# Tiles innermost in the transformed inputs and output banks of a Winograd convolution, x as sorted columns, logits off TensorE

## The edit

In `Vs`, `E`, `T1`, `T2`, `TA`, `TB` and the output banks the index of the tile is now innermost (56 columns of 7 tiles, not 7 rows of 56), so that a shift by one column is a shift by 7 elements and every matmul reads and writes one flat run. The host hands x over twice: as columns of 16 values (a chunk's 28 rows and 2 halo rows are 30; each column holds the rows of the chunk and its halo sorted by their place in the tile, so that each tap is a run of 7), and in the flat order in which the output is made and stored. Each chunk has a halo of its own and its zero row comes with the load. The combines over both channel halves become one instruction. The logits' dot product is two VectorE operations and an all-reduce over partitions on GpSimd; the exponential is taken in four parts of 32 partitions. The loops over epochs are unrolled. The order of the groups stays.

```diff
+HALO = CR + 2
+PIECE = HALO * W
...
-        Xs = sb("X", [P, 2 * CT * (HP - 1) + 1, W], F32)
-        X = [[Xs[:, i * (HP - 1):i * (HP - 1) + HP, :] for i in range(CT * b, CT * b + CT)] for b in range(2)]
+        X = sb("X", [P, 2, CH, CT, PIECE], F32)
...
+        FIRST_IN_COLUMN = (0, 22, 8, 15, 1, 23)
+
+        def column(b, chunk, c):
+            return X[:, b, chunk, c, :].rearrange("p (w i) -> p w i", i=HALO)
+
         def rows(b, chunk, i):
-            r = CR * chunk + i
-            return [X[b][c][:, r:r + M * (TR - 1) + 1:M, :] for c in range(CT)]
+            first = FIRST_IN_COLUMN[i]
+            return X[:, b, chunk, :, :].rearrange("p c (w i) -> p (c w) i", i=HALO)[:, :, first:first + TR]
...
         def v_in(j, part, c, kx):
             first, last = COLS[kx]
-            return tile_rows(Vs[:, j, part, c, :])[:, :, first + kx - 1:last + kx - 1]
+            return Vs[:, j, part, c, TR * (first + kx - 1):TR * (last + kx - 1)]
...
                         for a, b in ((0, 0), (0, 1), (1, 0)):
-                            mm = pe.matmul(tile_rows(bank(k, o))[:, :, first:last], Us[:, j, a, c, o, kx, :],
+                            mm = pe.matmul(bank(k, o)[:, TR * first:TR * last], Us[:, j, a, c, o, kx, :],
                                            v_in(j, b, c, kx), start=(at < 2 and i == 0),
...
-                if more:
-                    logits_mm(n + 1)
...
             def combine(dst, a, scale, d):
-                for c in range(CT):
-                    ins = dve.scalar_tensor_tensor(out=dst[c], in0=a[c], scalar=scale, in1=d[c],
-                                                   op0=ALU.mult, op1=ALU.add)
-                return ins
+                return dve.scalar_tensor_tensor(out=dst, in0=a, scalar=scale, in1=d, op0=ALU.mult, op1=ALU.add)
...
+                step(dve.tensor_scalar(weighed, attw[:, 0, :], pooled[:, 0:1], None, ALU.mult))
+                dve.scalar_tensor_tensor(out=weighed, in0=attw[:, 1, :], scalar=pooled[:, 1:2], in1=weighed,
+                                         op0=ALU.mult, op1=ALU.add).then_inc(weighed_ready, 1)
...
             def norm(n, b, chunk, c):
-                act.wait_ge(pooled_ready, n + 1)
-                y = X[b][c][:, 1 + CR * chunk:1 + CR * (chunk + 1), :]
+                act.wait_ge(shift_set, n + 1)
+                y = column(b, chunk, c)[:, :, 1 - chunk:HALO - chunk]
...
-                act.activation(ex[:, :], pS[:, 2 * CT:2 * CT + 1], ACT.Exp, bias=nattb[:, 0:1],
-                               scale=-1.0).then_inc(exp_ready, 1)
+                for k in range(K):
+                    own_rows = slice(CI * k, CI * (k + 1))
+                    ins = act.activation(ex[own_rows, :], logit[own_rows, k:k + 1], ACT.Exp, bias=nattb[own_rows, 0:1],
+                                         scale=-1.0)
+                ins.then_inc(exp_ready, 1)
...
+            def weigh(n):
+                pool.wait_ge(weighed_ready, n + 1)
+                pool.partition_all_reduce(logit, weighed, P, bass.bass_isa.ReduceOp.add).then_inc(logits, 1)
```

More of the change, by code:

```diff
@@ L43 @@
 F16 = mybir.dt.float16
+I8 = mybir.dt.int8
 I32 = mybir.dt.int32
@@ L64 @@
 E_FIRST = [
[4 rows of a table removed]
-]
-E_NEXT = [
[4 rows of a table removed]
[3 rows of a table added]
+]
+E_LATER = [
[3 rows of a table added]
 ]
-E_ORDER = (E_FIRST, E_NEXT)
+E_ORDER = (E_FIRST, E_LATER)
 V_LO_FIRST = [
-    (0, 3), (0, 4), (0, 2), (0, 1), (0, 0), (0, 5), (1, 2), (1, 1),
-    (1, 3), (1, 0), (1, 5), (1, 4),
-]
-V_LO_NEXT = [
-    (0, 1), (0, 3), (0, 2), (0, 4), (0, 5), (0, 0), (1, 1), (1, 2),
-    (1, 3), (1, 5), (1, 0), (1, 4),
+    (0, 3), (0, 4), (0, 2), (0, 1), (0, 0), (0, 5), (1, 2), (1, 1), (1, 3), (1, 0), (1, 5), (1, 4)
+]
+V_LO_LATER = [
+    (0, 1), (0, 3), (0, 2), (0, 4), (0, 5), (0, 0), (1, 1), (1, 2), (1, 3), (1, 5), (1, 0), (1, 4)
@@ L85 @@
 ]
-V_LO = (V_LO_FIRST, V_LO_NEXT)
+V_LO = (V_LO_FIRST, V_LO_LATER)
 U_LO_FIRST = [
-    (0, 2), (0, 1), (1, 1), (1, 2), (1, 3), (0, 3), (0, 5), (0, 0),
-    (1, 4), (0, 4), (1, 5), (1, 0),
-]
-U_LO_NEXT = [
-    (0, 1), (0, 2), (1, 1), (1, 2), (1, 3), (0, 3), (1, 4), (1, 0),
-    (0, 0), (0, 4), (1, 5), (0, 5),
+    (0, 2), (0, 1), (1, 1), (1, 2), (1, 3), (0, 3), (0, 5), (0, 0), (1, 4), (0, 4), (1, 5), (1, 0)
+]
+U_LO_LATER = [
+    (0, 1), (0, 2), (1, 1), (1, 2), (1, 3), (0, 3), (1, 4), (1, 0), (0, 0), (0, 4), (1, 5), (0, 5)
@@ L94 @@
 ]
-U_LO = (U_LO_FIRST, U_LO_NEXT)
+U_LO = (U_LO_FIRST, U_LO_LATER)
 V_HI_FIRST = [
-    (0, 4), (0, 3), (0, 1), (0, 2), (1, 1), (0, 0), (0, 5), (1, 2),
-    (1, 3), (1, 0), (1, 4), (1, 5),
-]
-V_HI_NEXT = [
-    (0, 1), (0, 3), (0, 2), (0, 4), (0, 0), (0, 5), (1, 2), (1, 1),
-    (1, 3), (1, 5), (1, 0), (1, 4),
+    (0, 4), (0, 3), (0, 1), (0, 2), (1, 1), (0, 0), (0, 5), (1, 2), (1, 3), (1, 0), (1, 4), (1, 5)
+]
+V_HI_LATER = [
+    (0, 1), (0, 3), (0, 2), (0, 4), (0, 0), (0, 5), (1, 2), (1, 1), (1, 3), (1, 5), (1, 0), (1, 4)
@@ L121 @@
[L121 to L125, removed]
-]
-SUMS = [(0, 0), (0, 1), (1, 0), (1, 1)]
-SHIFTS = [c for chunk, c in SUMS if chunk == 0]
+    (0, 2), (0, 1), (1, 1), (1, 5), (1, 2), (1, 3), (1, 4), (0, 3), (0, 5), (0, 0), (0, 4), (1, 0)
+]
@@ new lines @@
+U_HI_LATER = [
+    (0, 1), (0, 2), (1, 1), (0, 0), (1, 3), (1, 2), (1, 0), (1, 4), (0, 3), (0, 5), (1, 5), (0, 4)
+]
+U_HI = (U_HI_FIRST, U_HI_LATER)
+TAKES_ACT_LATER = [
+    (0, 1), (0, 0), (1, 0), (1, 1), (2, 0), (2, 1), (3, 0), (3, 1), (6, 0), (6, 1), (7, 0), (7, 1), (8, 0),
+    (8, 1), (9, 0), (9, 1)
+]
+TAKES_ACT = (TAKES_ACT_LATER,)
+TAKES_DVE_LATER = [
+    ("other", 2, 0), ("other", 3, 0), ("other", 2, 1), ("edge", 4, 0), ("other", 3, 1), ("edge", 4, 1),
+    ("edge", 5, 0), ("edge", 5, 1), ("rows", 3, 0), ("rows", 3, 1), ("other", 8, 0), ("other", 9, 0),
+    ("rows", 9, 0), ("other", 8, 1), ("other", 9, 1), ("edge", 10, 0), ("edge", 10, 1), ("edge", 11, 0),
+    ("rows", 9, 1), ("edge", 11, 1)
+]
@@ new lines @@
+TAKES_DVE = (TAKES_DVE_LATER,)
+GROUP_ORDER_LATER = [
+    (0, 0), (0, 1), (1, 0), (1, 1), (2, 0), (2, 1), (3, 0), (3, 1), (4, 0), (4, 1), (5, 0), (5, 1), (6, 0),
+    (6, 1), (7, 0), (7, 1), (8, 0), (8, 1), (9, 0), (9, 1), (10, 0), (10, 1), (11, 0), (11, 1)
+]
+GROUP_ORDER = (GROUP_ORDER_LATER,)
+SUMS_LATER = [
+    (0, 0), (0, 1), (1, 0), (1, 1)
+]
+SUMS = (SUMS_LATER,)
+TAKES_DVE_LAST = [
+    ("other", 2, 0), ("other", 3, 0), ("other", 2, 1), ("edge", 4, 0), ("other", 3, 1), ("edge", 4, 1),
+    ("edge", 5, 0), ("edge", 5, 1), ("rows", 3, 0), ("rows", 3, 1), ("other", 8, 0), ("other", 9, 0),
+    ("other", 8, 1), ("other", 9, 1), ("rows", 9, 0), ("rows", 9, 1), ("edge", 10, 0), ("edge", 10, 1),
+    ("edge", 11, 0), ("edge", 11, 1)
+]
@@ L131 @@
 MAXED = [1, 4, 6]
 SPLIT = ((8, 7), (6, 5), (4, 3), (2, 1), (0,))
-NE, NV, NU = len(E_NEXT), len(V_LO_NEXT), len(U_LO_NEXT)
-NA, ND = len(ACT_TAKES), len(DVE_TAKES)
+NE, NV, NU = len(E_LATER), len(V_LO_LATER), len(U_LO_LATER)
+NA, ND, NS = len(TAKES_ACT_LATER), len(TAKES_DVE_LATER), len(SUMS_LATER)
 EB = 4
@@ L174, in conv_kernel @@
         nmean32 = sb("nmean32", [P, CI], F32)
-        var32 = sb("var32", [P, CI], F32)
+        var32 = col
         sel = sb("sel", [P, CI], F32)
-        attw = sb("attw", [P, CT, P], F32)
+        attw = sb("attw", [P, CT, K], F32)
         small = sb("small", [P, 72], F32)
@@ L182, in conv_kernel @@
         wtop = small[:, 10:11]
+        weighed = small[:, 2:2 + K]
+        logit = small[:, 6:6 + K]
         wall = small[:, 11:12]
@@ L191, in conv_kernel @@
         total = small[:, 26:28]
-        unused = sb("unused", [P, CR * W // 2], mybir.dt.bfloat16)
+        unused = sb("unused", [P, CR * W // 2], I8)
         mv = sb("mv", [P, CT, 2], F32)
@@ L257, in conv_kernel @@
         std_ready = sem("std_ready")
-        pooled_ready = sem("pooled_ready")
+        shift_set = sem("shift_set")
+        weighed_ready = sem("weighed_ready")
         exp_ready = sem("exp_ready")
@@ L276, in conv_kernel, with own_rows, y_flat, both @@
         dve_step = sem("dve_step")
+        FIRST_IN_COLUMN = (0, 22, 8, 15, 1, 23)
+        def column(b, chunk, c):
+            return X[:, b, chunk, c, :].rearrange("p (w i) -> p w i", i=HALO)
         def rows(b, chunk, i):
-            r = CR * chunk + i
-            return [X[b][c][:, r:r + M * (TR - 1) + 1:M, :] for c in range(CT)]
-        def out_rows(b, chunk, o, r):
[L283 to L296, removed]
+            first = FIRST_IN_COLUMN[i]
+            return X[:, b, chunk, :, :].rearrange("p c (w i) -> p (c w) i", i=HALO)[:, :, first:first + TR]
+        def own_rows(b, chunk, c, first=0, last=W):
+            return column(b, chunk, c)[:, first:last, 1:HALO - 1]
+        def y_flat(b, chunk, o):
+            return X[:, b, chunk, o, 0:M * U]
+        def out_rows(b, chunk, o, r):
+            return y_flat(b, chunk, o)[:, U * r:U * (r + 1)]
+        def both(ap):
+            return ap.rearrange("p (q t) -> p q t", t=TR)
         def v_out(j, part):
@@ L302, in v_in @@
```

(141 more changed lines are left out.)

57 lines of the change are left out of this document (18 added, 39 removed), and 14 rows, old and new, of tables (E_FIRST, E_LATER, E_NEXT).

## The computation

```python
def _gn(v, G=32, eps=1e-5): ...   # group norm over 8 channels x 56 x 56, no affine

def _L0_conv_ref(x, weight, att_w, att_b):
    pooled = jnp.mean(x, axis=(2, 3))
    att = jax.nn.sigmoid(pooled @ att_w.T + att_b)          # (16, 4)
    agg_w = jnp.einsum('nk,kocij->nocij', att, weight)      # weights of each sample
    # 3x3 convolution, padding 1, of each sample with its own weights
...
x = x + _L0_conv_ref(_gn(x), weight, att_w, att_b)          # x: (16, 256, 56, 56) f32
```

## The kernel as it stood

| | before |
|---|---|
| median of 3 runs | 1317.84 us (1317.57 to 1319.83) |
| span of the profiled execution | 1316.9 us |
| PE busy | 1278.7 us (97%), 8656 matmuls |
| DVE busy | 1207.7 us (92%), 2119 instructions |
| ACT busy | 913.4 us (69%), 1442 instructions |
| POOL busy | 56.8 us (4%) |
| chain of waits, by engine | PE 83%, DVE 9%, ACT 3%, DMA 2% |
| PE idle until its first matmul | 22.8 us |

### One profiled run, no edit

One profiled execution on the slowest core, in us unless ns is written; L12 is line 12 of the kernel. 1 busy time (PEld: TensorE's weight loads), 2 busy tenths in 40 slices (PEclk: granted clock), 3 DMA queues, 4 the chain that ended last, 5 costly groups with the idle time before them and its releaser, 6 DMA issues.

```text
span 1316.9 us, 23092 instructions
## 1 busy us (share of the span) xinstructions
PE 1278.7 (97%) x8656; PEld 725.8 (55%) x8656; DVE 1207.7 (92%) x2119; ACT 913.4 (69%) x1442; POOL 56.8 (4%) x72
## 2 busy tenths in 40 slices
PE   2899999999999999999999999999999999999998
PEld 0355555555555555555555555555555555555555
DVE  7999999999999999999899998999999899998983
ACT  4966877867767676776767767676867766777531
POOL 0000000000000000000000000000000000000000
PEclk9899999999999999999999999999999999999999
DMA  9215645457553545535255552545535254552434
GB/s 378 109 65 147 183 108 142 143 142 211 130 132 91 150 120 148 148 69 152 77 148 144 132 147 62 133 116 148 147 77 151 80 151 132 148 147 56 103 93 143
DMA packets 30763, 174.59 MB, mean 133 GB/s; under 512 B 3520, under 2 KB 3776, under 8 KB 28352
## 3 DMA queue, kind: packets, MB, share of 16 engines
q1 hardware_dynamic: 20432, 113.94, 23.4%
q0 software_dynamic: 8928, 49.78, 22.5%
q10 hardware_dynamic: 1296, 9.44, 1.8%
HBM read 112.33 MB, written 51.38 MB: 124 GB/s over the span
## 4 chain that ended last, share of the span: by engine, by line
PE 83%; DVE 9%; ACT 3%; DMA 2%; issue 2%; SPq 0%; ACTq 0%; DVEq 0%; POOLq 0%
PE pM L472 76%; PE pG L437 6%; DVE Vs L648 1%; DMA W<-w_dram 1%; DMA X<-x_dram 1%; DVE W L897 1%; DVE T L591 1%; DVE E L616 1%; DVE E L630 1%; ACT Us L1110 1%; DVE X L755 1%; DVE X L743 1%; ACT unused L1088 1%; DVE T L624 0%; ACT Us L1033 0%
## 5 line engine op out<-in xcount | busy, mean ns | idle before, releaser
L472 PE MATMUL pM<-Vs,Us 128*128 128x385 f16 (+1 forms) x6912 | 1158.9, 330 | 1.6 <-DVE Us L643 1.3
L472 PEld LDWEIGHTS pM<-Vs,Us 128*128 128x128 f16 x6912 | 672.6, 98 | 486.4 <-issue 18.3
L1018 ACT CAST Vs<-E 128x784 f16<-128x784 f32 x192 | 159.9, 840 | 119.9 <-DVE E L616 61.2
L591 DVE SCALAR_TENSOR_TENSOR T<-X 128x392 f32<-128x392 f32 x384 | 193.4, 559 | 12.0 <-ACT X L1076 10.0
L648 DVE TENSOR_TENSOR Vs<-E,Vs 128x784 f16<-128x784 f32 x192 | 182.1, 968 | 0.7 <-ACT Vs L1018 0.7
L1033 ACT ACTIVATE Us<-E 128x768 f16<-128x768 f32 x120 | 96.4, 836 | 50.1 <-DVE E L630 50.1
L616 DVE SCALAR_TENSOR_TENSOR E<-T 128x784 f32<-128x784 f32 x128 | 119.1, 972 | 2.2
L437 PE MATMUL pG<-W,D 128*32 128x512 f16 (+1 forms) x1628 | 112.2, 418 | 9.3 <-ACT G L1070 4.8
L630 DVE SCALAR_TENSOR_TENSOR E<-G,T 128x768 f32<-128x768 f32 x128 | 117.0, 955 | 2.2
L1096 ACT ACTIVATE unused<-X,small 128x784 bf16<-128x784 f32 x120 | 113.8, 948 | 4.2 <-ACT small L1092 0.3
L643 DVE SCALAR_TENSOR_TENSOR Us<-E,Us 128x768 f16<-128x768 f32 x120 | 111.7, 951 | 0.2
(11 more groups left out here) (81 smaller groups left out, 595.4 us busy)
## 6 DMA issues: line engine op xcount, KB each, us to landing
X<-x_dram SPq DMA_DIRECT2D x66, 784.0 KB, 5.4
out_dram<-X SPq DMA_DIRECT2D x64, 784.0 KB, 3.8
X<-x_dram POOLq DMA_DIRECT2D x62, 784.0 KB, 8.1
W<-w_dram SPq DMA_DIRECT2D x9, 1024.0 KB, 20.3
G<-W ACTq DMA_DIRECT2D x9, 1024.0 KB, 4.8
attw<-attw_dram SPq DMA_DIRECT2D x1, 128.0 KB, 8.3
small<-attb_dram SPq DMA_DIRECT2D x1, 0.5 KB, 10.3
```

Source lines behind the costliest of these rows:

```text
L472: mm = pe.matmul(tile_rows(bank(k, o))[:, :, first:last], Us[:, j, a, c, o, kx, :], v_in(j, b, c, kx), start=(at < 2 and i == 0), stop=(i ...
L591: ins = dve.scalar_tensor_tensor(out=dst[c], in0=a[c], scalar=scale, in1=d[c], op0=ALU.mult, op1=ALU.add)
L1018: act.copy(v_out(j, 0), e_buf(n, ("V", chunk, j))).then_inc(v_hi, 1)
```

## Measured

| | before | after |
|---|---|---|
| median | 1317.7 us | 1307.78 us |
| lowest to highest | 1317.56 to 1319.83 us | 1306.81 to 1309.21 us |
| span of the profiled execution (its own time) | 1316.9 us | 1307.3 us (1309.21 us) |
| DVE busy, instructions | 1207.7 us, 2119 | 1195.1 us, 1894 |
| ACT busy | 913.4 us | 930.0 us |

The account below looks back on a forecast made before the run. TensorE was taken to bound the kernel. From 1318 us, less 22 for the pattern and 6 for the logits matmuls, plus 6 for new waits and 2 for the start, came 1298 us, range 1276 to 1317.

Parts of the forecast that it names:

- The bound: TensorE bounds the kernel: its steady epochs leave it no idle time, and nearly all of it is matmuls from `Vs` to `pM`.
- the logits matmuls: They leave TensorE's queue: 0.50 us in each of 15 epochs, some of it overlapped, so 6 us gained.
- The pattern: Seven-segment access of the strided group matmuls: two thirds of about 5 ns excess in each of 6912, 22 us gained.
- new waits of TensorE on VectorE: A quicker TensorE would wait anew on VectorE, which is 92% busy: 6 us lost.
- the start: At the kernel's start, loads of x a seventh larger and the reduction on the path: 2 us lost.
- later norms: In ScalarE's queue, norms longer (16 rows' columns for 14) behind exponentials 1 to 2 us later; VectorE already waits 1.00 us.
- Two readings of sizes: Loads of x at the start a seventh larger; norms in ScalarE's queue over 16 rows' columns for 14.
- The joined combines: Joining the pairs of VectorE's input combines gives back about 1 us an epoch.
- The strongest way to the other side: Excess is group boundaries: matmuls gain nothing, later norms and attention cost TensorE about 1 us per epoch; 1329 us, slower 0.12.

## Afterwards

### Why the prediction was right in direction and twice too large

The main cause of the measured 10 us is the flat access of the group matmuls, on input and bank together. Put alone into the kernel before, it gave 0.9928 [0.9913, 0.9944], 9.5 us, of the whole change's 0.9919 [0.9907, 0.9931].

- The bound. TensorE was said to bound the kernel and to idle nowhere in its steady epochs. That held: a steady epoch went from 78.61 to 77.57 us, all of it in TensorE's own queue (0.7 us in the group matmuls, 0.36 us where the logits matmuls stood).
- The pattern, predicted 22 us: this is the step that failed, by its size. It took an excess of 5 ns over the columns at 2.4 GHz in each of 6912 matmuls and gave two thirds of it, a guess by its own words, to the seven segments of a strided access. The excess was read against flat keep-clock matmuls "near their 160 ns", from 41 of them counted in a window of 6.50 us. A count of 41 can't tell 160 from 162.5 ns, and their starts are 162.5 ns apart. So 2.5 ns of the 5 belong to any matmul. A third of the matmuls, those of 392 columns, were flat already and stayed at 165.8 ns. Only the 4608 of 385 columns had something to lose, and the mean fell by 1.54 ns, 10.6 us over 6912; the run with the pattern alone measured 9.5 us.
- The other terms, predicted -6 us for the logits matmuls, +6 us for new waits of TensorE on VectorE and +2 us for the start. The profiled executions show about 15 times 0.36 us, so -5.4 us; waits of 8.2 us for 3.5 us, so +4.7 us; and a first group at 53.64 us for 53.40 us, so +0.2 us. The prediction had no term for TensorE's clock, which fell in this execution and cost 1.7 us. With the matmuls' -10.6 us that makes -9.4 us, and the spans are 9.6 us apart. Signs and near cancelling were right. With the logits moved alone in the kernel before, the ratio was 1.0006 [0.9997, 1.0015], no change that can be told: 3.6 us won in the steady epochs, 2.8 us lost in the five early ones and 1.5 us at the start. Part of the last is chance, as kernels with the same start differ by 1 us.
- Where those waits are. The prediction saw them come from later norms, which hold up VectorE. The longer wait of VectorE for the norms did come in a steady epoch (1.75 us for 1.00 us) and cost TensorE nothing. TensorE's waits are in epochs 0 to 4 only; up to epoch 3 VectorE also splits many weights and is busy 76 to 79 us of each 79 to 85 us. There TensorE's savings turn into waiting: up to epoch 4 the changed kernel needs 402.1 us, the old one 401.0 us. With the attention operations moved ahead of a 0.97 us operation in the changed kernel, waits of 3.9 us went from epochs 0 to 3 and about 3 us came back elsewhere, with 0.9921 for 0.9919. That supports VectorE's total as the pace there, and no run shortened that total to prove it.
- Two readings of sizes were off, and a term held. A column of x has 30 values (28 rows and 2 of halo), not 16 for 14: the loads are 840 KB for 784 KB, a fourteenth larger and not a seventh, and a norm goes over 29 rows for 28 and takes 1734 ns for 1685 ns. The joined combines gave back 1.1 us an epoch on VectorE, as forecast.
- The strongest way to the other side, that the excess was group boundaries and the matmuls gain nothing, didn't happen: a group's 18 matmuls went from 2823 to 2798 ns with the pattern alone.

So the direction was right for the reason given, and the forecast gain of 20 us was twice the measured one because one term was. What the rest of the change did (the layout for the other engines, the joined combines, the unrolled loops) was not run alone: the pattern's 0.9928 and the logits' 1.0006 multiply to 0.9934, and the 2 us to 0.9919 are not clear of noise.

The long wait before the third group and the clock at 1.2 GHz behind it are not explained: with one exponential instead of four the start was 1.1 us earlier and both stayed. The clock fell behind waits of 2.14 to 2.20 us in three traces and stayed at 2.4 GHz behind waits of 2.07 and 2.17 us in two others. Its fall cost the profiled execution 1.7 us.

### What to carry to other kernels

Read the price of a matmul from the starts of single ones against a flat one of nearly the same size in the same trace, not from counts in a short window, and multiply it only with the matmuls whose pattern really changes. Flattening one side of a matmul's access is worth nothing or less here (0.9998 for the bank, 1.0039 for the input); both sides must be flat. Taking work off the bounding engine pays only in the stages that it bounds: look at each stage for the engine that is next, and count the gain for the others alone.

### What the runs showed of the hardware

At 2.4 GHz flat matmuls of 384 and 392 columns started 162.5 and 165.8 ns apart, 2.5 ns more than their columns at that clock. A flat 385-column matmul took 163.7 ns on average; seven segments of 55 made it 166.1 ns when input and bank both have them, or when only the input has them, and 167.5 ns when only the bank has them. For tap 0 alone the four are 163.3, 165.8, 165.8 and 168.1 ns. With everything flat, the first matmul of the tap that reads 7 elements further on still took 166.7 ns where its two followers took 162.5 and 163.3 ns; no run tells why. An all-reduce over partitions on GpSimd showed 0.97 to 1.98 us in the traces, and 1.07 to 1.09 us in all epochs behind the start.
